# A low-rank feed-forward layer computed at rank 32, in row and column groups of the array

### What is the reference?

```python
def _L1_ffn_ref(x, U1, V1, b1, U2, V2, b2):
    P = jnp.einsum('bsd,dr->bsr', x, U1)            # U1 128 x 32
    H = jax.nn.gelu(jnp.einsum('bsr,rf->bsf', P, V1) + b1)   # V1 32 x 512
    Q = jnp.einsum('bsf,fr->bsr', H, U2)            # U2 512 x 32
    return jnp.einsum('bsr,rd->bsd', Q, V2) + b2    # V2 32 x 128
...
x = x + jnp.tanh(g_ffn[1]) * _L1_ffn_ref(_layernorm(x, axis=-1), L1_ffn_U1, L1_ffn_V1, L1_ffn_b1, L1_ffn_U2, L1_ffn_V2, L1_ffn_b2)
```

### What was edited?

The layer gets a body of its own and no longer calls `feed_forward`. The merged matrices are not built. U1 is loaded four times side by side (128 x 128), so that one matmul leaves the rank-32 product in four copies, one in each 32-partition group. The expansion takes V1 in four parts, one to a row group, into four PSUM banks; the reduction writes four partial products to four column groups of one bank; V2, loaded four times, sums them in the projection. Two intermediate copies are new: ScalarE's of the rank product and VectorE's of the reduction. All four GELUs of a round are ended before the reduction begins, and the layernorm runs two rounds ahead (`tiles_ahead`, an existing helper).

```diff
--- before.py
+++ after.py
@@ -1829,13 +1829,180 @@
 
 
 def low_rank_ffn(k, io):
-    def loads(io, s):
+
+
+    nc = k.nc
+    H = 512
+    C = H // P
+    R = 32
+    GATE = 5
+    with ExitStack() as ctx:
+        m = Scope(nc, ctx, "l1f")
+        u1 = m.sb("u1", [P, C, R])
+        v1 = m.sb("v1", [P, P])
+        u2 = m.sb("u2", [P, C, R])
+        v2 = m.sb("v2", [P, D])
+        b1 = m.sb("b1", [P, C])
+        b2, b2_gated = m.sb("b2", [P, D]), m.sb("b2_gated", [P, D])
+        bank_z, bank_p, bank_q, bank_o = (m.banks("bank_" + n)[0] for n in "zpqo")
+        h_banks = m.banks("hidden", C)
+        norm = Norm(k, m, bank_z)
+        low = [m.sb(f"low{p}", [P, RT]) for p in range(2)]
+        hid = [[m.sb(f"hid{p}_{c}", [P, RT]) for c in range(C)] for p in range(2)]
+        back = m.sb("back", [P, RT])
+        sg = k.counter
+        low_done, low_ready = sg("low_done"), sg("low_ready")
+        hidden, activated = sg("hidden"), sg("activated", C)
+        back_done, back_ready, projected = sg("back_done"), sg("back_ready"), sg("projected")
+        biased, added = sg("biased"), sg("added")
         n = "L1_ffn_"
-        return [(s["u1"][:, :], io[n + "U1"]), (s["v1"][:, :], io[n + "V1"]),
-                (s["u2"][:, :, :], chunked(io[n + "U2"])), (s["v2"][:, :], io[n + "V2"]),
-                (s["b1"][:, 0, :], io[n + "b1"].rearrange("(c p) -> p c", p=P)),
-                (s["b2"][:, 0, :], row_on_all(io[n + "b2"], D))]
-    feed_forward(k, io, "l1f", 5, ACT.Gelu_apprx_tanh, dict(w1=[0], low_rank=True, loads=loads))
+        loads = [(u1[:, c, :], io[n + "U1"]) for c in range(C)]
+        loads += [(v1[R * c:R * (c + 1), :], io[n + "V1"][:, c * P:(c + 1) * P]) for c in range(C)]
+        loads += [(v2[R * c:R * (c + 1), :], io[n + "V2"]) for c in range(C)]
+        loads += [(u2[:, :, :], chunked(io[n + "U2"])), (b1[:, :], io[n + "b1"].rearrange("(c p) -> p c", p=P)),
+                  (b2[:, :], row_on_all(io[n + "b2"], D))]
+        loaded, prep = k.once("weights", 16 * len(loads)), k.once("prep_dve", 1)
+        block = ctx.enter_context(nc.Block())
+
+        @block.sync
+        def _(sp):
+            for dst, src in loads:
+                sp.dma_start(dst, src, allow_slow_non_contiguous=True).then_inc(loaded.sem, 16)
+
+        @block.gpsimd
+        def _(g):
+            opens(g, norm.eps_added, norm.rstd, biased)
+
+            def bias_in_advance(r):
+                g.wait_ge(*norm.normed.now(r))
+                k.paced(g)
+                xr = k.x[:, bass.ds(r * T, T), :]
+                g.tensor_tensor(xr, xr, b2_gated[:, :].unsqueeze(1).broadcast_to([P, T, D]), ALU.add)\
+                    .then_inc(biased.sem, 1)
+
+            def before():
+                norm.pool(g, 0, 0)
+                norm.pool(g, 1, 1)
+                g.wait_ge(*prep.now(0))
+
+            def body(r, p, ahead, behind):
+                if ahead >= 2:
+                    norm.pool(g, r + 2, p)
+                bias_in_advance(r)
+            tiles_ahead(g, before, body, lambda: None)
+
+        @block.vector
+        def _(v):
+            opens(v, *norm.opened_by_vector(), back_ready, added)
+
+            def add(r):
+                v.wait_ge(*projected.now(r))
+                v.wait_ge(*biased.now(r))
+                xr = k.x[:, bass.ds(r * T, T), :]
+                v.scalar_tensor_tensor(xr, bank_o[:, :].rearrange("p (t d) -> p t d", t=T),
+                                       k.gate[:, GATE:GATE + 1], xr, ALU.mult, ALU.add).then_inc(added.sem, 1)
+
+            def before():
+                norm.vector(v, 0, 0)
+                norm.vector(v, 1, 1)
+                v.wait_ge(*loaded.now(0))
+                v.tensor_scalar(b2_gated[:, :], b2[:, :], k.gate[:, GATE:GATE + 1], None, ALU.mult)\
+                    .then_inc(prep.sem, 1)
+
+            def body(r, p, ahead, behind):
+                if ahead >= 2:
+                    norm.statistics(v, r + 2, p)
+                if behind:
+                    add(r - 1)
+                if ahead >= 2:
+                    norm.finish(v, r + 2, p)
+                v.wait_ge(*projected.ago(r, 1))
+                v.wait_ge(*back_done.now(r))
+                v.tensor_copy(back[:, :], bank_q[:, :]).then_inc(back_ready.sem, 1)
+            tiles_ahead(v, before, body, lambda: add(ROUNDS - 1))
+
+        @block.scalar
+        def _(a):
+            opens(a, norm.ready, low_ready, activated)
+            load_table(k, a, ACT.Gelu_apprx_tanh)
+            a.wait_ge(*loaded.now(0))
+
+            def rows(r, p):
+                norm.scalar(a, r, p, low_done)
+
+            def rank(r, p):
+                a.wait_ge(*low_done.now(r))
+                a.wait_ge(*hidden.ago(r, 2))
+                a.activation(low[p][:, :], bank_p[:, :], ACT.Identity).then_inc(low_ready.sem, 1)
+
+            def before():
+                rows(0, 0)
+                rank(0, 0)
+                rows(1, 1)
+
+            def body(r, p, ahead, behind):
+                a.wait_ge(*back_done.ago(r, 2))
+                a.wait_ge(*hidden.now(r))
+                for c in range(C):
+                    a.activation(hid[p][c][:, :], h_banks[c][:, :], ACT.Gelu_apprx_tanh,
+                                 bias=b1[:, c:c + 1]).then_inc(activated.sem, 1)
+                if ahead:
+                    rank(r + 1, 1 - p)
+                if ahead >= 2:
+                    rows(r + 2, p)
+            tiles_ahead(a, before, body, lambda: None)
+
+        @block.tensor
+        def _(pe):
+            opens(pe, norm.turned, low_done, hidden, back_done, projected)
+            pe.wait_ge(*loaded.now(0))
+
+            def rank(r, p):
+                pe.wait_ge(*norm.ready.now(r))
+                pe.wait_ge(*low_ready.ago(r, 1))
+                pe.matmul(bank_p[:, :], u1[:, :, :].rearrange("p c r -> p (c r)"), norm.zT[p][:, :],
+                          start=True, stop=True).then_inc(low_done.sem, 1)
+
+            def expand(r, p):
+                pe.wait_ge(*low_ready.now(r))
+                pe.wait_ge(*activated.ago(r, 1))
+                k.paced(pe)
+                for c in range(C):
+                    part = slice(R * c, R * (c + 1))
+                    last = pe.matmul(h_banks[c][:, :], v1[part, :], low[p][part, :], start=True, stop=True)
+                last.then_inc(hidden.sem, 1)
+
+            def reduce(r, p):
+                pe.wait_ge(*activated.now(r))
+                pe.wait_ge(*back_ready.ago(r, 1))
+                k.paced(pe)
+                for c in range(C):
+                    last = pe.matmul(bank_q[R * c:R * (c + 1), :], u2[:, c, :], hid[p][c][:, :], start=True, stop=True)
+                last.then_inc(back_done.sem, 1)
+
+            def project(r):
+                pe.wait_ge(*back_ready.now(r))
+                pe.wait_ge(*added.ago(r, 1))
+                for t in range(T):
+                    last = pe.matmul(bank_o[:, t * D:(t + 1) * D], back[:, t * P:(t + 1) * P], v2[:, :],
+                                     start=True, stop=True)
+                last.then_inc(projected.sem, 1)
+
+            def before():
+                norm.tensor(pe, 0, 0)
+                rank(0, 0)
+                norm.tensor(pe, 1, 1)
+
+            def body(r, p, ahead, behind):
+                expand(r, p)
+                if behind:
+                    project(r - 1)
+                if ahead:
+                    rank(r + 1, 1 - p)
+                reduce(r, p)
+                if ahead >= 2:
+                    norm.tensor(pe, r + 2, p)
+            tiles_ahead(pe, before, body, lambda: project(ROUNDS - 1))
 
 
 def routed_ffn(k, io):
```

### What does the profiler show before the change?

How to read it: one execution, slowest core, us unless ns; L and a number is a source line. 1 busy time by engine, 2 the same in 40 slices (tenths; PEclk the granted TensorE clock), 3 DMA queues, 4 the chain that set the end, 5 groups by cost and what they waited for, 6 DMA issues and landing times. The chain is left out here.

```text
span 3078.3 us, 48536 instructions
## 1 busy us (share of the span) xinstructions
PE 2106.8 (68%) x16126; PEld 1424.5 (46%) x16126; DVE 1642.9 (53%) x3977; ACT 990.2 (32%) x1463; POOL 519.4 (17%) x686
## 2 busy tenths in 40 slices
PE   3730777566665777769889999972225655699997
PEld 1210444445553444446645555541115555466665
DVE  1310666445554999975355555559975556222220
ACT  2200222222333666644345555440001111133332
POOL 2100000004442001003122212202221212100110
PEclk8655899787876999989999999995556666699999
DMA  4012000230001000000033332310000000000001
GB/s 109 0 18 48 0 0 0 70 101 1 0 0 19 2 0 0 0 4 0 28 98 81 85 85 81 83 42 0 0 5 0 0 0 0 24 0 0 0 0 55
DMA packets 142266, 80.12 MB, mean 26 GB/s; under 512 B 93824, under 2 KB 124848, under 8 KB 142192
## 3 DMA queue, kind: packets, MB, share of 16 engines
q1 hardware_dynamic: 142192, 79.15, 9.8%
HBM read 49.21 MB, written 29.91 MB: 26 GB/s over the span
## 5 line engine op out<-in xcount | busy, mean ns | idle before, releaser
L1818 PEld LDWEIGHTS l3f_out<-l3f_w,l3f_hid 128*128 128x128 f32 x1536 | 196.6, 192 | 76.7 <-issue 76.7
L1761 ACT ACTIVATE l3f_hid<-l3f_hidden,l3f_b 128x512 f32<-128x512 f32 x192 | 131.9, 687 | 212.7 <-PE l3f_hidden L1808 212.7
L1818 PE MATMUL l3f_out<-l3f_w,l3f_hid 128*128 128x128 f32 x1536 | 197.3, 275 | 0.0
L1711 DVE SCALAR_TENSOR_TENSOR all_x<-l3f_out,all_gate,all_x 128x512 f32 (+1 forms) x16 | 12.0, 751 | 292.0 <-PE l3f_out L1818 292.0
L2154 PE MATMUL l2x_ctx<-all_cT,l2x_w_k 128*128 (+1 forms) x1024 | 131.3, 281 | 1.4 <-ACT l2x_kA L2077 1.1
L1808 PE MATMUL l3f_hidden<-l3f_ze,l3f_w 128*128 128x512 f32 x256 | 131.0, 594 | 0.0
L2154 PEld LDWEIGHTS l2x_ctx<-all_cT,l2x_w_k 128*128 128x128 f32 x1024 | 119.1, 191 | 14.2 <-issue 11.7
L2167 PE MATMUL l2x_ctx<-l2x_w_v,l2x_cT 128*64 128x512 f32 x512 | 124.0, 605 | 2.3 <-ACT l2x_kA L2077 1.5
L1948 POOL TENSOR_TENSOR l2x_pos<-l2x_pos,l2x_barred 128x512 f32<-128x512 f32 x64 | 82.7, 1293 | 253.2 <-DMA l2x_pos<-score_by_offset 174.3
L2476 PE MATMUL l2f_turned<-all_ident,l2f_xd 128*128 128x128 f32 x64 | 17.8, 434 | 149.3 <-DVE l2f_xd L2402 149.3
L2146 PE MATMUL l2x_posb<-l2x_w_pos,l2x_zT 128*32 128x380 f32 x1024 | 98.8, 504 | 24.0 <-ACT l2x_zT L233 21.0
(11 more groups left out here) (437 smaller groups left out, 5187.1 us busy)
## 6 DMA issues: line engine op xcount, KB each, us to landing
score_by_offset<-l2x_offset_term SPq DMA_DIRECT2D x64, 380.0 KB, 2.3
l2x_pos<-score_by_offset SPq DMA_DIRECT2D x256, 64.0 KB, 2.0
l0e_w<-in_L_ffn_e_W_dram SPq DMA_DIRECT2D x32, 256.0 KB, 3.0
l_delta<-rows SPq DMA_DIRECT2D x32, 128.0 KB
l0e_wg<-in_L_ffn_e_Wg_dram SPq DMA_DIRECT2D x16, 256.0 KB, 3.6
out_dram<-all_x SPq DMA_DIRECT2D x4, 1024.0 KB, 9.2
l3f_w<-in_L_ffn_w_dram SPq DMA_DIRECT2D x4, 256.0 KB
l1x_bias<-rel_by_query SPq DMA_DIRECT2D x2, 256.0 KB, 4.4
```

The lines of the kernel that those rows point to most:

```text
L1761: a.activation(hid[n % HB][:, :], hidden_banks[n % HB][:, :], func, bias=b1[:, e, c:c + 1]).then_inc(activated.sem, 1)
L1818: last = pe.matmul(out_bank[p][:, t * D:(t + 1) * D], hid[o % HB][:, t * P:(t + 1) * P], w2[order[e]][:, c, :], start=(o == 0 and t == 0), ...
```

### How long did it take before?

| | |
|---|---|
| time, median of 3 | 3076.94 us (3072.78 to 3086.07) |
| the profiled execution's own time | 3080.11 us |
| its span | 3078.3 us |
| TensorE busy over the span | 2106.8 us, 68% |
| VectorE, ScalarE, GpSimd | 53%, 32%, 17% |
| mean granted TensorE clock | 0.818 |
| the layer: first load issued | 1378.47 us |
| first and last GELU start | 1396.1 us, 1512.0 us |
| last addition to x starts | 1514.7 us |

### What happened to the run time?

Faster: a run takes 0.58% less time than it did.

The changed kernel took 3059.13 us (median of 5, 3057.07 to 3060.99) against 3076.94 us before (median of 5, 3072.19 to 3086.07): a ratio of 0.9942, 95% interval 0.9923 to 0.9961, or 17.8 us less. That is a gain just over 0.5%. The profiled execution took 3059.13 us, its span is 3057.4 us, TensorE was busy 2062.5 us of it, at a mean granted clock of 0.815.

The account below looks back on a forecast made before the run. TensorE bounded the old round (7.4 us), a loop of hand-overs the new one (5.7 us). Rounds saving 27 us, start some 2, less 1 for the tail and 5 for the clock, gave -23 us: 3054 us, 8 in 10 between 3040 and 3069.

Parts of the forecast that it names:

- What bounded the layer before: Steady rounds of the low-rank layer: TensorE busy for the whole 30 us, about 7.4 us a round, other engines with slack.
- The groups overlap: Reduction and expansion: row and column groups run side by side, reduction about 1.04 us at 512 columns, expansion 1.2 us.
- The forecast's way to a slower kernel: Expansion: row groups do not overlap, 3.4 us on the loop, clock lowered, stage some 20 us longer, 3097 us; slower 0.05.
- A loop and no full engine sets the new round: New round: GELUs, reduction, transposes, expansion and hand-overs in a loop, about 5.7 us; VectorE, about 5 us, just inside.
- the four GELUs: Step of the new round's loop: four GELUs of 0.69 us.
- 2 us won at the start: Layer start: no merging of weights but fifteen loads replacing six, so the first GELU comes some 2 us earlier.
- 27 us in the rounds: Sixteen rounds of the layer, each 1.7 us shorter, save 27 us.
- 1 us lost at the end: Layer end: the longer tail takes 1 us back.
- a lower clock inside the changed layer: TensorE work on the loop, 2.7 us a round: a clock of 0.76 would cost up to 13 us; 5 taken.
- -23 us in the layer: Sum of the forecast's terms for rounds, start, tail and clock: -23 us.

Follow-up runs that it names:

- second pair of traces: The changed kernel and the kernel before, each run once more with nothing edited: 3052.76 us and 3070.54 us, one execution each.

### Why was the prediction right, and where its sum was off?

The main cause of the measured outcome: the low-rank layer went from 137.0 to 107.2 us because its products at rank 32 run four at a time on quarters of the array, and 8.2 of these 29.8 us were given back in the routed feed-forward layer, whose instructions are unchanged. With the same rank but the quarters one behind the other the layer took 217.8 us and the kernel 3162.67 us, slower than before the change (3076.94 us). The arithmetic saved by the low rank is therefore worth nothing here without the groups: eight instructions on 32 rows, one behind the other, took 3.69 us, no less than the 3.4 us that eight take on the whole array.

**What bounded the layer before.** The prediction said TensorE, at 7.4 us a round. Right: it was busy for all of a 30 us stretch, with 178 instructions, and from one addition to the next it is 7.44 us.

**The groups overlap.** Forecast from other layers of the same kernel: 1.04 us for the reduction, 1.2 us for the expansion. Measured 1.06 and 1.14 us. The Trainium skill, in "TensorEngine Tiling (Array Packing)", section "Theoretical Speedup", gives up to four times for a dimension of 32 or less. The trace comes close to it: eight instructions of 0.43 us, 3.4 us, in 1.06 us, 3.2 times, and in 1.14 us, 3.0 times. The forecast's way to a slower kernel, an expansion of 3.4 us because the row groups would not overlap and a stage 20 us longer than before, did not come. That case, with the row groups alone serial, was not run. With both kinds serial the layer was 110.6 us longer than with the groups, where the durations at full clock gave 75 us; the clock was lower, 0.73 to 0.83 in four stretches of 30 us.

**A loop and no full engine sets the new round.** Forecast 5.7 us, measured 5.53 us on average. Doubling the transposes, work that lies in the loop and not on VectorE, lengthened the layer by 3.5 to 4.5 us, so the transposes are shown to lie in the loop and VectorE's additional copy is not what sets the pace. Two terms were off and partly cancelled: the four GELUs were counted at 0.69 us each, 2.75 us, but follow each other in 2.42 us; and in every second round the transposes and the expansion start 0.91 us apart in place of 0.59 us, with TensorE waiting for no other engine, which the sum did not have. The Trainium skill, in "TensorEngine Tiling (Array Packing)", section "PSUM Bottleneck", says that after such a speed-up the copies out of PSUM may become the limit. Here it agrees in part: the reading of PSUM by the GELUs is 2.42 of 5.5 us of the loop, with TensorE's three steps taking most of the rest.

**Start, rounds and tail.** Forecast 2 us won at the start, 27 us in the rounds and 1 us lost at the end. The start won nothing in this trace: 17.8 us from first load to first GELU against 17.7 us, with TensorE waiting 10.8 us from the first load for the last of fifteen; in three more traces with the new layer it won 0.6 to 1.5 us. The tail, from the end of the last GELU to the end of the last addition, grew from 2.7 to 4.0 us. From first to last GELU the layer won 31.2 us (115.9 to 84.7 us), since a round became 1.9 us shorter (7.44 to 5.53 us) where the forecast had 1.7; together 29.8 us, as measured.

**The clock.** The term that failed is this one: the sum took 5 us for a lower clock inside the changed layer, from a stretch elsewhere in which TensorE was 64% busy at a clock of 0.76. Inside the layer the clock was 1.00 in the stretch of 30 us read above, with TensorE busy 25.7 us of it, and 0.995 from the first GELU to the last. The loss came in another layer, the routed feed-forward, whose instructions nobody had touched: 398.7 us before, 406.9 us after, and 398.8 and 407.0 us in a second trace of each kernel. In each of its rounds TensorE pauses for VectorE. Before, thirteen of fourteen pauses were 1.82 us and in this trace the clock held behind all fourteen; after, they were 1.85 to 2.19 us, and it fell to 1.2 GHz behind five of them, each of which cost some 1.7 us. The one slow round in two traces of the kernel before came behind the last pause, of 1.91 us. The length of the pause alone does not decide: over all traces the clock never fell behind the 33 pauses of 1.82 us and always behind the five of 2.19 us, but in the changed kernel it fell behind four of the six pauses of 1.92 us and held behind the other two. The Trainium skill, in "TensorE: Matmul & The Clock Gate", section "HAM oscillation — how this bites in real kernels", describes losses of this kind, from longer gaps in which TensorE waits for transfers between bursts of matmuls. These traces agree in kind, with gaps of 1.85 to 2.19 us.

What lengthened the pause was the place of VectorE's loop in its instruction stream. The kernel before, with nothing but 42 semaphore increments put ahead of that loop, as many as the change has added there in instructions, took 407.0 us in the routed layer, with the same sequence of slow rounds and the same 2.19 us pause, and 136.1 us in the low-rank layer. With 22 more put ahead in the changed kernel, the pauses were 1.82 to 1.91 us, three rounds were slow and the layer took 402.7 us. Why the place makes VectorE begin its addition up to 0.4 us later is not shown. One sign of the first delay exists: in all five traces with a pause of 2.19 us a transfer of 8192 bytes of instructions starts 0.65 to 0.67 us behind the late addition, and in the other three there is none at that place. The later pauses, of 1.85 to 1.93 us, have no such transfer.

**The account.** In the two profiled executions compared above the sum closes: 29.8 us won in the layer, less 8.2 us in the routed layer and 0.7 us elsewhere, are the 20.9 us between their spans (3078.3 and 3057.4 us). The medians are only 17.8 us apart, and executions of one kernel differ in stages that nobody changed: over eight traces the first load of the low-rank layer, ahead of every change, was issued between 1368.9 and 1385.0 us. In the second pair of traces, 17.6 us apart, the layer won 30.0 us and the routed layer lost 8.2 us; 1.9 us were won ahead of the layer and 6.2 us lost in the attention behind it. From the end of the low-rank layer to the start of the quantized one it took 560.0 to 561.1 us in the three traces with merged matrices, and 561.8, 566.2, 565.2 and 567.3 us in the four with the faster layer; in the last three the clock was 0.84 to 0.86, in place of 0.96 to 1.00, in the second 40 us of it. The first two of these four are the same kernel. Whether this is a second give-back was not tried.

That the forecast of 3054 us came so near to 3059 us is in part luck. It had -23 us in the layer and nothing elsewhere. The layer gave -29.8 us: 5 us because the lower clock did not come, 4.2 us more in the rounds, 2.4 us less at start and tail. The routed layer, which the sum did not have, then took 8.2 us back.

### What carries over to other kernels?

A product that fills a quarter of TensorE was worth having here only because four of them ran side by side; before choosing a low rank, a narrow head or a small expert, look for four independent row or column groups, and read from the trace what such a set costs. Once the full engine is relieved, write down the loop of hand-overs between engines and price each step by start-to-start times, since neighbouring instructions overlap and a turn of the loop costs issue time. And compare the unchanged stages too: here a stage in which TensorE pauses once a round lost 2% (398.8 to 407.0 us) because code on VectorE stood at another place. Compare them trace by trace, for the medians of whole runs hide effects of this size.

### What did the runs show of the hardware that had not been expected?

- The place of an unchanged loop in VectorE's instruction stream changed when its instructions began by up to 0.4 us in a round. Mostly through TensorE's clock that became 8.2 us in a stage of 399 us (398.8 to 407.0 us). The same sequence of rounds came back to 0.02 us in five traces of four kernels whose starting times of the stage differed by up to 110 us.
- TensorE busy for all of 30 us, but mostly with one quarter of the array at a time, had a granted clock of 0.76; with four quarters side by side, and busy for only 25.7 of 30 us, it had 1.00. Being busy without a gap did not hold the clock.
- Four GELUs of 0.69 us on tiles of 128 x 512 in a row took 2.42 us, 0.33 us less than their sum.
